# Two constant matrices and one weight load in a fused attention and Fourier-filter kernel: loaded, split and placed another way

## The diff under test

- `di` is asked for behind all weight loads of turn 0, no longer ahead of those of blocks 1 to 3.
- Its three splits D0.0, D0.1 and D0.2 move from between M0.0 and B0.0 in `ORDER` to between B1.4 and A3.3.
- The second weights of a block are loaded in two transfers, of 96 rows and of 1 row.
- `same` is not loaded: a 16x384 matrix `member` (which group a channel is in) is loaded first of all and rounded by ScalarE; seven matmuls make `same` from it in PSUM, and ScalarE copies that to SBUF.

```diff
@@ qkv_stage
+            sp.dma_start(member, member_in).then_inc(member_loaded, 16)
             for t in range(CT):
                 if t == QT:
-                    sp.dma_start(table[:, :, :], same_in).then_inc(table_loaded, 16)
                     load_w(sp, 0)
                 sp.dma_start(xs[:, t, :], x[t * P:(t + 1) * P, :]).then_inc(x_loaded[t], 16)
...
-            act.wait_ge(table_loaded, 16)
-            act.activation(same[:, :, :], table[:, :, :], ACT.Copy).then_inc(same_set, 1)
+            act.wait_ge(member_loaded, 16)
+            act.activation(member_r, member, ACT.Copy).then_inc(member_set, 1)
+            act.wait_ge(same_mm, 1)
+            act.activation(same[:, :, :], ps_same.rearrange("p (i n) -> p i n", n=P), ACT.Copy).then_inc(same_set, 1)
             split_weights(0)
...
+            pe.wait_ge(member_set, 1)
+            for i, (a, b) in enumerate(SAME_PAIRS):
+                mm = pe.matmul(ps_same[:, i * P:(i + 1) * P], member_r[:, a * P:(a + 1) * P], member_r[:, b * P:(b + 1) * P],
+                               start=True, stop=True)
+            mm.then_inc(same_mm, 1)
             pe.wait_ge(same_set, 1)
@@ filter_stage
-            G1.0 F0.0 F0.1 G2.0 i2.0 G3.0 F0.2 F0.3 e2.0 i2.1 e2.1 A0.0 G4.0 G5.0 G6.0 F1.0 G7.0 F1.1 N0.0 A0.1 M0.0 D0.0
-            F1.2 A0.2 F1.3 N0.1 H0.0 A0.3 M0.1 D0.1 A1.0 F2.0 F2.1 H0.1 A1.1 N0.2 A1.2 F2.2 F2.3 D0.2 B0.0 A1.3 M1.0 B0.1
+            G1.0 F0.0 F0.1 G2.0 i2.0 G3.0 F0.2 F0.3 e2.0 i2.1 e2.1 A0.0 G4.0 G5.0 G6.0 F1.0 G7.0 F1.1 N0.0 A0.1 M0.0
+            F1.2 A0.2 F1.3 N0.1 H0.0 A0.3 M0.1 A1.0 F2.0 F2.1 H0.1 A1.1 N0.2 A1.2 F2.2 F2.3 B0.0 A1.3 M1.0 B0.1
             B0.2 H1.0 M1.1 F3.0 A2.0 B0.3 B0.4 H1.1 A2.1 F3.1 M2.0 A2.2 A2.3 B1.0 B1.1 M2.1 F3.2 B1.2 H2.0 F3.3 B1.3 A3.0
-            B1.4 H2.1 A3.1 T0.0 T0.1 A3.2 B2.0 A3.3 M3.0 B2.1 T0.2 T0.3 B2.2 M3.1 I0.0 H3.0 B2.3 B2.4 H3.1 I0.1 E0.0 B3.0
+            B1.4 D0.0 H2.1 A3.1 T0.0 D0.1 T0.1 A3.2 B2.0 D0.2 A3.3 M3.0 B2.1 T0.2 T0.3 B2.2 M3.1 I0.0 H3.0 B2.3 B2.4 H3.1 I0.1 E0.0 B3.0
             T0.4 B3.1 T0.5 E0.1 B3.2 T0.6 I1.0 T0.7 E1.0 B3.3 B3.4 I1.1 E1.1
...
             def load_w2(k, j):
                 sp.wait_ge(b_mm, after(k - 1, BI, BN * j + BN - 1))
-                dst = f(wt[:, j, :]).rearrange("p (a n) -> p a n", a=2)[:, :, W1C:FW]
-                sp.dma_start(dst, w_scr[k * QB + j].rearrange("p (a n) -> p a n", a=2)[:, :, W1C:FW]).then_inc(w2_loaded[j], 16)
+                for rows in (slice(0, BS), slice(BS, BS + 1)):
+                    dst = f(wt[rows, j, :]).rearrange("p (a n) -> p a n", a=2)[:, :, W1C:FW]
+                    sp.dma_start(dst, w_scr[k * QB + j, rows].rearrange("p (a n) -> p a n", a=2)[:, :, W1C:FW]).then_inc(w2_loaded[j], 16)
...
             load_w2(0, 0)
             sp.wait_ge(flt.p_mm_done, PROJECT_ITEMS)
             sp.wait_ge(flt.d_lo, 2 * QTILES)
-            sp.dma_start(raw, di_in).then_inc(c_loaded, 16)
             for j in range(2, QB):
                 load_w1(0, j)
                 load_w2(0, j - 1)
             load_w2(0, QB - 1)
+            sp.dma_start(raw, di_in).then_inc(c_loaded, 16)
```

More of the change, by code:

```diff
@@ L35 @@
 GROUP = C // 32
+GROUPS = C // 2 // GROUP
 NBLK = 8
@@ L281, in v_constants, with qkv_stage @@
     pool.memset(f(att.v[:, r, :, 3, :]), 0.0).then_inc(att.consts_set, 1)
-def qkv_stage(nc, block, sem, mem, x, w_qkv, b_qkv, same, ident, identr, same_in, ident_in, att, qk_scr, v_scr):
+def qkv_stage(nc, block, sem, mem, x, w_qkv, b_qkv, same, ident, identr, member_in, ident_in, att, qk_scr, v_scr):
     CW = 2 * P
@@ L313, in qkv_stage @@
         parts = sb("q_parts", [P, 2, QT, 2], F32R)
-        table = mem.x1[:, 4, 0:len(SAME_PAIRS) * P].rearrange("p (i n) -> p i n", n=P)
+        member, member_r = mem.x1[0:GROUPS, 4, 0:QT * P], mem.rb[0:GROUPS, CT - 1, 0:QT * P]
         bias = sb("q_bias", [P, 2 * CT])
@@ L319, in qkv_stage @@
         ps_g = ps[:, BANKS - 1, :]
+        ps_same = ps[:, 0:2, :].rearrange("p b n -> p (b n)")[:, 0:len(SAME_PAIRS) * P]
         x_loaded = [sem(f"q_x_loaded{t}") for t in range(CT)]
         w_loaded = [sem(f"q_w_loaded{r}") for r in range(2)]
-        same_set, table_loaded, const_loaded, bias_loaded = sem("q_same_set"), sem("q_table_loaded"), sem("q_const_loaded"), sem("q_bias_loaded")
+        same_set, const_loaded, bias_loaded = sem("q_same_set"), sem("q_const_loaded"), sem("q_bias_loaded")
+        member_loaded, member_set, same_mm = sem("q_member_loaded"), sem("q_member_set"), sem("q_same_mm")
         bn_done, agg_done = sem("q_bn_done"), sem("q_agg_done")
@@ L1181, in second @@
                 if n == 0:
-                    pe.wait_ge(w2_loaded[j], 16 * (k + 1))
+                    pe.wait_ge(w2_loaded[j], 32 * (k + 1))
                     pe.wait_ge(h_lo, after(k, 2 * QB, 2 * j + 1))
@@ L1428, in _, with build @@
                         low_half(k, t, par)
-def build(nc, x, w_qkv, b_qkv, w_proj, b_proj, w1, b1, w2, b2, same_in, ident_in, df_in, di_in, out):
+def build(nc, x, w_qkv, b_qkv, w_proj, b_proj, w1, b1, w2, b2, member_in, ident_in, df_in, di_in, out):
     xv = x.rearrange("c h w -> c (h w)")
@@ L1501, in build @@
                     att.ps_o = att.ps[:, 4:6, :].rearrange("p h n -> p (h n)")
-                    qkv_stage(nc, block, sem, mem, xv, w_qkv, b_qkv, same, ident, identr, same_in, ident_in, att, qk_scr, v_scr)
+                    qkv_stage(nc, block, sem, mem, xv, w_qkv, b_qkv, same, ident, identr, member_in, ident_in, att, qk_scr, v_scr)
                     attend_stage(nc, block, sem, mem, identr, att, w_proj, b_proj, b_qkv[2 * C:3 * C], w1, w2, b2, qk_scr, v_scr, den_scr, den_t, rec_t, rec_scr,
@@ L1510, in constants @@
 def constants():
[L1512 to L1515, removed]
+    member = (np.arange(GROUPS)[:, None] == np.arange(QT * P)[None, :] // GROUP).astype(np.float32)
     h, w = np.divmod(np.arange(QUAD), W // 2)
@@ L1536, in constants @@
                 di[at:at + REST, KCH - 1], di[at + 32:at + 32 + REST, KCH - 1] = ire[rest], iim[rest]
-    return {"same": same, "ident": np.eye(P, dtype=np.float32), "df": df, "di": di}
+    return {"member": member, "ident": np.eye(P, dtype=np.float32), "df": df, "di": di}
 CORES = 8
```

## The program it belongs to

```python
def _gn(v, G=32, eps=1e-5):                      # 24 channels x 32 x 32 are one group
    g = v.reshape(B_, G, C_ // G, H_, W_)
    m, s = mean(g, (2, 3, 4)), var(g, (2, 3, 4))
    return ((g - m) / sqrt(s + eps)).reshape(v.shape)
x = x + attention(_gn(x))                        # 12 heads of 64, 1024 tokens, qkv and output projection
# layer 1, with 8 blocks of 96 channels
xf = rfft2(_gn(x))                               # 32 x 17 frequencies
xr, xi = complex_mul(xf, w1) + b1
xr, xi = (xr, xi) * (sqrt(xr**2 + xi**2 + 1e-8) > 0.01)
xr, xi = complex_mul((xr, xi), w2) + b2
x = x + irfft2(xr + i xi)
```

## Where the time went without the edit

| what | before |
|---|---|
| median of 3 runs, slowest core | 655.59 us |
| profiled execution: its time / span of its slowest core (core 0) | 657.94 us / 656.1 us |
| spans of the 8 cores | 650.2 to 656.1 us |
| PE busy, share of the span | 611.0 us, 93% |
| DVE / ACT / POOL busy | 445.3 / 384.5 / 143.4 us |
| load of `di` (1152 KB): issued at, time to landing | 523.80 us, 18.27 us |
| load of a block's second weights (`f_w`, 291.0 KB) just before it: issued at | 523.01 us |
| DMA rate of the core from about 531 to 535 us / in the slices after, to 545 us | up to 350 GB/s / 23 to 28 GB/s |
| PE busy from 530 to 545 us, core 0 / the other seven | 3.44 us / 3.65 to 6.93 us |
| first matmuls of the inverse transform | 578.99 us |
| load of `same` (128x896 f32) in the chain that ended last: start, length | 2.14 us, 10.89 us |

### Its profile

How to read it: one execution, slowest core, us unless ns; L and a number is a source line. 1 busy time by engine, 2 the same in 40 slices (tenths; PEclk the granted TensorE clock), 3 DMA queues, 4 the chain that set the end, 5 groups by cost and what they waited for, 6 DMA issues and landing times.

```text
span 656.1 us, 8861 instructions; the slowest of 8 cores (650.2 to 656.1 us)
## 1 busy us (share of the span) xinstructions
PE 611.0 (93%) x3244; PEld 517.7 (79%) x3244; DVE 445.3 (68%) x613; ACT 384.5 (59%) x597; POOL 143.4 (22%) x151
## 2 busy tenths in 40 slices
PE   1899999999999999999999999999899848899996
PEld 0688999888887787878788887878688647799985
DVE  3872323553358888888888878866758738886775
ACT  1342222223268989999898998898520217564861
POOL 4410000000030033213302220110734137424015
PEclk9898999999999999999999999999899877899999
DMA  8435999452369484486458447000620131020122
GB/s 228 140 103 169 277 284 259 144 177 107 118 170 246 69 186 121 76 178 159 91 125 186 124 71 160 17 16 19 211 66 1 28 104 37 27 72 26 56 80 97
DMA packets 73930, 79.13 MB, mean 121 GB/s; under 512 B 34412, under 2 KB 56700, under 8 KB 73760
## 3 DMA queue, kind: packets, MB, share of 16 engines
q1 hardware_dynamic: 72016, 73.14, 42.0%
q0 software_dynamic: 1872, 5.43, 3.0%
HBM read 52.26 MB, written 26.29 MB: 120 GB/s over the span
## 4 chain that ended last, share of the span: by engine, by line
PE 82%; DVE 8%; DMA 6%; issue 2%; ACT 2%; SPq 1%; POOLq 0%; POOL 0%; ACTq 0%
PE a_ps L539 15%; PE a_ps L542 8%; PE a_ps_m L189 7%; PE a_ps L229 7%; PE a_ps L654 7%; PE a_ps L230 7%; PE a_ps L655 7%; PE a_ps L656 7%; PE f_ps_i L1211 4%; PE f_ps_b L1192 3%; PE p_ps L992 3%; DMA f_late<-in_di 3%; PE f_ps_a L1174 2%; PE f_ps_f L1156 2%; DMA x<-in_same 2%
## 5 line engine op out<-in xcount | busy, mean ns | idle before, releaser
L218 DVE TENSOR_REDUCE a_mx<-a_ps_m 128x1 fp32r<-128x1024 f32 x96 | 117.4, 1223 | 35.9 <-PE a_ps_m L189 35.9
L257 DVE TENSOR_TENSOR a_pl<-x,xt 128x1024 fp32r<-128x1024 f32 x96 | 117.4, 1223 | 13.5 <-ACT xt L248 13.4
L240 ACT ACTIVATE x<-a_ps 128x1024 f32<-128x1024 f32 x96 | 97.9, 1020 | 19.6 <-PE a_ps L230 17.1
L248 ACT ACTIVATE xt<-x 128x1024 fp32r<-128x1024 f32 x96 | 101.7, 1060 | 2.8
L539 PE MATMUL a_ps<-vd,xt 128*128 128x512 f32 x288 | 92.1, 402 | 1.1 <-POOL rb L348 1.1
L229 PE MATMUL a_ps<-a_q,a_k 128*128 128x512 f32 x192 | 76.1, 396 | 0.0
L654 PE MATMUL a_ps<-xt,vd 128*128 128x512 f32 x192 | 75.8, 395 | 0.2 <-ACT x L276 0.2
L230 PE MATMUL a_ps<-a_q,a_k 128*128 128x512 f32 x192 | 75.7, 394 | 0.0
L655 PE MATMUL a_ps<-a_pl,vd 128*128 128x512 f32 x192 | 75.5, 393 | 0.0
L656 PE MATMUL a_ps<-xt,vd 128*128 128x512 f32 x192 | 75.4, 392 | 0.0
L539 PEld LDWEIGHTS a_ps<-vd,xt 128*128 128x128 f32 x288 | 55.8, 195 | 13.2 <-POOL rb L348 1.2
(11 more groups left out here) (168 smaller groups left out, 1094.6 us busy)
## 6 DMA issues: line engine op xcount, KB each, us to landing
qk_scr<-x SPq DMA_DIRECT2D x24, 512.0 KB, 2.8
a_q<-qk_scr SPq DMA_DIRECT2D x36, 256.0 KB, 6.4
a_k<-qk_scr SPq DMA_DIRECT2D x36, 256.0 KB, 7.3
wp<-in_L_conv_w_qkv SPq DMA_DIRECT2D x9, 768.0 KB, 7.2
v_scr<-x SPq DMA_DIRECT2D x24, 256.0 KB, 4.3
vd<-v_scr SPq DMA_DIRECT2D x12, 512.0 KB, 9.0
w_scr<-xt POOLq DMA_DIRECT2D x8, 509.2 KB, 6.9
o_raw<-in_x SPq DMA_DIRECT2D x6, 512.0 KB, 12.0
```

The source lines that it names most:

```text
L218: dve.reduce_max(att.mx[:, r, c:c + 1], att.ps_m[:, :], axis=AX.X).then_inc(att.max_read, 1)
L240: act.activation(att.prob[:, s % RP, :], att.ps_s[:, s % RS, :], ACT.Exp, scale=1 / math.sqrt(D)).then_inc(att.exp_done, 1)
L248: act.activation(att.ph[:, s % RP, :], att.prob[:, s % RP, :], ACT.Copy).then_inc(att.hi_done, 1)
L257: dve.tensor_tensor(att.pl[:, w, :], att.prob[:, w, :], f(att.ph[:, w, :]), ALU.subtract).then_inc(att.lo_done, 1)
```

## Timing with the edit

New time over old: 0.9844, so faster.

The changed kernel took 645.51 us (median of 4 runs) beside 654.96 us for the kernel before: ratio 0.9844, 95% interval 0.9802 to 0.9886, or 10.2 us less. One of its four runs (697.36 us), in which one die ran at a lower granted clock than the other, is in the median but not in the ratio, which is one of mean times. The profiled execution spans 643.3 us on its slowest core, core 6 (all cores: 633.9 to 643.3 us).

A forecast was written before the change was run, and what follows sets the result against it. The prediction took TensorE to idle behind ScalarE's wait for the inverse matrix in the filter's first turn. Its sum: 655.6 - 11.6 - 1.9 + 1.5 - 0.8 = 642.8 us, range 638 to 648 us.

The forecast's parts named there:

- The hole of 11.6 us goes: Filter's first turn: moving the splits some 25 us later takes ScalarE's wait for the inverse matrix off the path, saving 11.6 us.
- should spread better: Second weights' load: the 96-row form should spread better over the engines than the 97-row one; no time of its own.
- The strongest way to no gain: Weight loads stay at 25 GB/s, 291 KB taking some 12 us each; weights and matrix arrive late, hole moves there: 655 us.
- The clock, 1.9 us back: Matmuls around the hole: twelve took 2.90 us behind it against 1.71 before; with six on either side, 1.9 us back.
- Given back, 1.5 us: Filter: GpSimd's folding shares time with VectorE's work, and its low parts stand shortly ahead of the first inverse: 1.5 us charged.
- The start, 0.8 us: Kernel start: first averaging no longer waits for the loaded group matrix, and 448 KB less are loaded: 0.8 us saved.

## Afterwards

### Why the prediction came out as it did

**The main cause.** The kernel takes 10.2 us less because ScalarE no longer stands 11.0 to 13.4 us, depending on the core, in front of the inverse matrix, with TensorE idle behind it. The root of that wait is the form of another transfer: a block's second weights were loaded as 97 rows, which move at 25 GB/s (one sixteenth of the engines: DMA share 0.07), so 291 KB take some 12 us (194 packets of 1536 bytes, 16 per us); the matrix's last packets, and all later weights, stood behind them. On the slowest core before, 120 of the matrix's 128 packets had ended by 535.29 us, and the last eight, one sixteenth of it, ended one by one from 539.16 to 541.60 us; after the change all 128 ended between 528.28 and 532.30 us. With the load in 96 and 1 rows and nothing else changed, the kernel took 647.67 us, ratio 0.9912, which is 5.8 us of the gain. With the splits of the matrix moved in the step order and nothing else, 655.82 us, ratio 1.0002. With everything but the row split, 672.01 us, ratio 1.0276. Row split and moved splits together gave 0.9854, the full change 0.9844. So the moved splits bring the rest, if the difference is more than noise, and only where the rows are split too.

The Trainium skill, on the page "DMA: Bandwidth & Descriptors", section "Why a DMA increments its semaphore by 16 and not by 1", has the rule behind this: a transfer is shared by the largest number of engines, up to 16, that divides the slowest dimension of both sides. By it 97 and 53 rows go to one engine, 49 to seven, 44 to eleven, 48 and 96 to sixteen. The traces agree: 25 GB/s for 97 rows, tails at 23 to 28 GB/s for 53, and none for 49, 48 and 96.

**The hole of 11.6 us goes: right, but credited to the wrong part.** The prediction said that the move of the splits takes the wait off the path, and treated the row split as something that "should spread better". The runs say otherwise. The move alone removes the hole (from 30.6 to 20.6 us between the first forward transform and the first product with second weights) and then pays it back: with the splits moved alone, TensorE waited for second weights 4.7 to 8.8 us on the eight cores (on the slowest, 2.6 us for those of block 1 and 2.9 us for those of block 2), and its matmuls from the first forward transform on took 116.7 us in place of 113.0 us (mean of the cores), with the granted clock at 0.61 from 560 to 580 us on the slowest core. Before, the hole in TensorE's work hid how late the weights were. The row split carries the change.

**The strongest way to no gain: right in kind, too small.** The prediction said that with weights at 25 GB/s the hole would move and the time be 655 us. With the row split taken back from the full change, the hole moved and grew to 22.8 us of TensorE idle, and the kernel took 672.01 us. The matrix, now behind all weights, was asked for 23 us later than in the full change, because requests for weights ahead of it held SyncE for up to 12.3 us; that delay was not in the prediction.

**The clock, 1.9 us back: right in kind.** Twelve matmuls that took 2.90 us behind the hole take 1.75 us. Over the whole filter, from the first forward transform to the end, TensorE's matmuls took 113.0 us before and 111.5 us after (mean of the cores), 1.5 us less. From 515 to 600 us the cores before spent 13.7 to 27.3 us at the half level (median 20.5), after the change 0 to 13.7 us (median 6.8). A part of the time before fell into the hole, where it costs nothing. Where waits for weights came in its place, with the splits moved alone, it did cost: a core with 24 us at the half level in a row took 139.0 us for the filter, one with 6.8 us and a longer wait for weights 132.3 us.

**Given back, 1.5 us: this is the term that was mis-sized.** From the first forward transform to the end the cores took 135.3 us before and 125.4 us after (means), 9.9 us less. TensorE's wait behind the hole was 12.0 of these, but its idle time fell only from 22.3 to 13.9 us: 3.5 us of other idle time came in its place, where 1.5 us had been charged. Two kinds of wait are new on all eight cores, 2.3 and 1.7 us, one for each source that the prediction had named; smaller ones came and went beside them. The first is GpSimd's fold of the next turn's input (GpSimd is busy 14.61 of the 15 us from 530 us). VectorE's steps of the mask beside it are long, and in the second turn, with GpSimd idle, the same steps are short:

```profile
531.88 0.96 DVE L1350 TENSOR_TENSOR f_sq<-f_sq 96x272 f32<-96x272 f32 x1
532.88 1.69 DVE L1352 SCALAR_TENSOR_TENSOR f_hf<-f_sq,f_hf 96x544 f32<-96x544 f32 x1
...
600.72 0.43 DVE L1350 TENSOR_TENSOR f_sq<-f_sq 96x272 f32<-96x272 f32 x1
601.18 0.72 DVE L1352 SCALAR_TENSOR_TENSOR f_hf<-f_sq,f_hf 96x544 f32<-96x544 f32 x1
```

One mask costs 2.65 us there in place of 1.15. Such long masks were there before too, but the first of them (530.42 to 533.46 us) and the first fold (530.15 to 536.2 us) lay in the hole and cost nothing. Now they stand between TensorE's matmuls, which wait 1.0 and 1.4 us for VectorE at 529.36 and 534.99 us. The second is GpSimd's low part of the matrix, which the moved splits put beside VectorE's step on the hidden part; that step takes 1.90 us there and 0.72 us at 547.00 us, with GpSimd idle, and TensorE's next product with second weights starts right behind it:

```profile
556.85 1.82 POOL L1436 TENSOR_TENSOR f_di<-f_late,f_di 128x768 fp32r<-128x768 f32 x1 [10.08 <-ACT f_di L1303]
...
557.35 1.90 DVE L1358 TENSOR_TENSOR f_hh<-f_hf,f_hh 96x544 fp32r<-96x544 f32 x1 [0.92 <-ACT f_hh L1279]
...
559.36 1.25 PE L1203 MATMUL f_ps_b<-f_w,f_hh 97*128 97x192 f32 x6 [1.72 <-issue]
```

This wait of 1.7 us stands in the profile with row split and moved splits too, and not in that with the row split alone. Why VectorE's steps are longer beside GpSimd's is read from where the lines stand; no run moved the fold or the low parts away.

**The start, 0.8 us: missed.** With the group matrix alone made on the chip the kernel took 1.0019 of the time before (0.9998 to 1.0041). The wait for the matrix was indeed 0.56 us long, but it hid a load of x that ends just as late (the third tile's statistics start at 12.36 us, before at 11.56), so the averaging started at 14.44 us, before at 14.06 (slowest cores).

**The sum.** Predicted 642.8 us, 12.8 us less; measured 645.5 us, 10.2 us less by the ratio, inside the range of 638 to 648 us. By term, in the profiles: 12.0 us of wait and 1.5 us of clock come off, 3.5 us are given back, and the start brings nothing, 10.0 us in all. The two slowest cores of the profiles lie 12.8 us apart, just what was predicted, but that agreement is chance: 2.5 us of it are in the qkv stage, where the profiled execution before ran at a granted clock of 0.81 on every core, 14 to 22 us in all, and the profiles of six other kernels with either start, none of them at 0.81, show 163.4 to 164.3 us beside 166.0 before.

### What to carry to other kernels

When a transfer lands late, look first at what is on the same queues just before it, and at its GB/s over time: a flat line at one sixteenth of the rate (here 25 GB/s, DMA share 0.07) points to a transfer on one engine, and the number of rows can be the reason; splitting off the odd row is a one-line repair. A wait removed by reordering steps can be worth nothing if a slower chain lies just beneath it (here 12 us per block of weights, and splits moved alone gave a ratio of 1.0002): before moving work, ask when the next inputs land if everything is 10 us earlier. In a list that all engines follow in order, a step that may wait for a transfer holds up everything behind it on its engine, wherever it is put (here 22.8 us of TensorE idle at the later place), so ask for its data's landing time before choosing the place.

### What the runs showed of the hardware

- Rows and engines: 97 and 53 rows moved at 23 to 28 GB/s; 96, 49, 48 and 44 rows did not, with over 300 GB/s at peak when several loads were under way.
- SyncE's own requests take long behind transfers of 97 or 53 rows: asking for the matrix took 12.38 us behind four 97-row transfers, and 0.39 us in the changed kernel, where it is in the same place; with 44 and 53 rows a request for first weights took up to 8.75 us. The requests behind such a one wait with it.
- A third granted clock beside the two levels: 0.81 for 3 to 15 us at a stretch in the qkv stage and again between 464 and 483 us, on all cores of both dies, in the profiled execution of the kernel before and in that with 44 and 53 rows, and in none of the other seven. The Trainium skill, page "TensorE: Matmul & The Clock Gate", section "Seeing it yourself", tells of a level of 13/16 (0.8125) for a whole die under a current limit. The value agrees with the trace; what set it off in one execution and not in the next no run here shows.
